# A table of steps for every task of the scans, 24 pooled B products, single gathers

## The edit

The rules that gave tasks their steps (offsets before and after a unit or a batch) are replaced by one table, `AT`, with a step for every task; many tasks move by one to three steps, and `FIRST` has another order. GpSimd makes the B product of chunk 1 in 24 units in place of 29: units 2, 7, 9, 15, 20, 25 and 28 go to VectorE, 30 and 31 come to GpSimd. The B loads have a step of their own in each batch, and quarter 1 can wait for either engine. A gather task now fetches one tile of rows, not two (or four, in the last case).

```diff
-B_LOAD_AT = (27, 27, 29, 30)
-X_AT = (0, 23, 22, 22)
-GATHER_AT, SILU_ROWS_AT = (58, 79, 100), (62, 85, 105)
-AFTER = dict(TA=1, UA=2, UC=2, GA=1, XA=1, EV=1, BA=1, OM=2,
-             XS=1, XM=1, XR=2, XP=2, XN=3)
-BEFORE = dict(D=8, DX=7, DE=6, DP=6, DW=5, DM=3)
...
+POOLED_UNITS = (1, 3, 4, 5, 6, 8, 10, 11, 12, 13, 14, 16, 17, 18, 19, 21, 22, 23, 24, 26, 27, 29, 30, 31)
+B_LOAD_AT = ((26, 28, 29, 29), (29, 30, 27, 29), (30, 31, 27, 31))
+AT = {
...
+    "X": (23, 53, 86),
+    "XM": (24, 54, 87),
+    "XR": (25, 55, 88),
+    "XN": (25, 56, 89),
+    "D": (2, 7, 15, 25, 30, 40, 49, 56, 63, 72, 80, 88, 91, 103, 110),
+    "DX": (3, 7, 17, 25, 31, 41, 49, 58, 64, 73, 80, 90, 95, 105, 110),
+    "DP": (5, 10, 17, 27, 30, 43, 50, 57, 65, 75, 80, 91, 98, 107, 111),
+    "DW": (5, 12, 18, 27, 35, 43, 52, 59, 66, 75, 82, 92, 99, 107, 114),
+    "DM": (5, 13, 21, 29, 38, 46, 53, 61, 69, 78, 85, 94, 102, 109, 117),
+    "E": (13, 14, 18, 22, 24, 27, 30, 31, 33, 40, 43, 44, 47, 52, 56),
+    "EV": (14, 16, 20, 22, 26, 28, 31, 32, 34, 40, 44, 47, 48, 53, 57),
+    "FG": (57, 57, 78, 80, 98, 100, 102, 104),
+    "SF": (61, 84, 109),
...
+}
+FIRST = ("UA", "OA", "G", "LG", "XM", "FG", "BE", "E", "CH", "DP", "DE", "XS", "X", "XR", "B", "OF", "D", "OL",
+         "XP", "OM", "XN", "UC", "XT", "BL", "OQ", "SU", "EV", "GA", "DX", "RO", "U", "RP", "DW", "T", "RT", "LN",
+         "SC", "O", "OP", "BA", "TA", "DM", "Y", "XA", "OR")
...
+    for kind, steps in AT.items():
+        for task, q in zip(tasks_of(kind), steps):
+            put(q, *task)
...
 def pooled(q):
-    return CH <= q < CHUNKS - 2 * CH and q % CH == POOLED
+    return q % CH == POOLED and q // CH in POOLED_UNITS
...
                 if which == 0:
+                    if b:
+                        sp.wait_ge(wb_done, on_vector(last + 1))
                     if b and c == POOLED:
                         sp.wait_ge(pb_done, on_gpsimd(last + 1))
-                    elif b:
-                        sp.wait_ge(wb_done, on_vector(last + 1))
...
-                    if b + 1 < BATCHES and r == B_LOAD_AT[c]:
+                    if b + 1 < BATCHES and r == B_LOAD_AT[b][c]:
                         load_bc(b + 1, c, 0)
...
                         if b == 1:
-                            pool.wait_ge(out_done, TB * b)
+                            pool.wait_ge(out_done, tt + 1)
...
-                        for tt in range(TB):
-                            tile = TB * b + tt
-                            pool.indirect_dma_start(rows_of(b, tt), None, ys,
...
+                        tile = TB * b + tt
+                        pool.indirect_dma_start(rows_of(b, tt), None, ys,
...
```

More of the change, by code:

```diff
@@ L90 @@
 SUM = 2
-U_AT = ((), (2, 4, 9, 20), (0, 3, 6, 19), (3, 15, 17, 18))
-G_AT = ((3, 4), (6, 8, 11, 19), (1, 4, 10, 18), (4, 6, 13, 17))
-X_AT = (0, 23, 22, 22)
-SILU_AT = (6, 23, 21, 21)
-E_AT = (13, 15, 18, 21, 25, 27, 30, 31, 34, 39, 42, 45, 48, 52, 56)
-O_AT = ((60, 65, 74, 75), (84, 87, 90, 101), (107, 113, 119, 121))
-GATHER_AT, SILU_ROWS_AT = (58, 79, 100), (62, 85, 105)
-LAST_O_AT = (116, 125)
-AFTER = dict(TA=1, UA=2, UC=2, GA=1, XA=1, EV=1, BA=1, OM=2,
-             XS=1, XM=1, XR=2, XP=2, XN=3)
@@ new lines, with tasks_of @@
+B_LOAD_AT = ((26, 28, 29, 29), (29, 30, 27, 29), (30, 31, 27, 31))
+AT = {
[43 rows of a table added]
+}
+FIRST = ("UA", "OA", "G", "LG", "XM", "FG", "BE", "E", "CH", "DP", "DE", "XS", "X", "XR", "B", "OF", "D", "OL",
+         "XP", "OM", "XN", "UC", "XT", "BL", "OQ", "SU", "EV", "GA", "DX", "RO", "U", "RP", "DW", "T", "RT", "LN",
+         "SC", "O", "OP", "BA", "TA", "DM", "Y", "XA", "OR")
+LAST = CHUNKS + SUM + 3
+def tasks_of(kind):
+    pairs, late = range(1, PAIRS), range(BP, PAIRS)
+    tiles = [(b, g) for b in range(BATCHES) for g in range(GJ)]
+    halves = [(b, tt, h) for b in range(BATCHES - 1) for tt in range(TB) for h in range(2)]
+    if kind in ("D", "DX", "DE", "DP", "DW", "DM"):
+        return [(kind, p) for p in pairs]
+    if kind in ("U", "UA", "UC", "SU"):
+        return [(kind, p) for p in late]
+    if kind in ("X", "XS", "XM", "XR", "XP", "XN"):
+        return [(kind, b) for b in range(1, BATCHES)]
+    if kind in ("XT", "XA", "E", "EV"):
+        return [(kind, k) for k in range(ETILES)]
+    if kind in ("G", "GA"):
+        return [(kind,) + t for t in tiles if t not in ((0, 0), (0, 1))]
+    if kind in ("O", "OM"):
+        return [(kind,) + t for t in halves]
+    if kind == "OA":
+        return [(kind, b, tt) for b, tt, h in halves if h]
+    if kind == "FG":
+        return [(kind, b, tt) for b in range(BATCHES) for tt in range(TB)]
+    if kind in ("CH", "RT", "RO", "RP", "OR", "OF"):
+        return [(kind,)]
+    if kind == "OQ":
+        return [(kind, 1), (kind, 0)]
+    count = {"Y": UNITS, "B": PAIRS - 1, "BA": PAIRS - 1, "SG": BATCHES, "SF": BATCHES - 1, "SC": TT}.get(kind, 2)
+    return [(kind, n) for n in range(count)]
@@ L567, in _ @@
                     if t[0] == "FG":
-                        b = t[1]
+                        _, b, tt = t
                         if b == 0:
@@ L572, in _ @@
                         if b == 1:
-                            pool.wait_ge(out_done, TB * b)
+                            pool.wait_ge(out_done, tt + 1)
                         if b == 2:
                             pool.wait_ge(y_taken, JT * (b + 1))
-                        for tt in range(TB):
-                            tile = TB * b + tt
-                            pool.indirect_dma_start(rows_of(b, tt), None, ys,
-                                                    bass.IndirectOffsetOnAxis(ap=slot[:, tile:tile + 1], axis=0)
-                                                    ).then_inc(l_fg[tile], 16)
+                        tile = TB * b + tt
+                        pool.indirect_dma_start(rows_of(b, tt), None, ys,
+                                                bass.IndirectOffsetOnAxis(ap=slot[:, tile:tile + 1], axis=0)
+                                                ).then_inc(l_fg[tile], 16)
                     if t[0] == "OA":
```

## What the kernel has to compute

```python
xn = layernorm(x)                                   # x: (4, 256, 512)
u, gate = split(xn @ W_in.T)                        # 1024 channels each
u = silu(causal_conv4(u) + conv_b)
dt, B, C = split(u @ Wx.T, [32, 48]); each rms-normalised
delta = softplus(dt @ Wdt.T + dt_bias)
for t in range(256):                                # per channel d, state n
    state = exp(delta[t] * A) * state + (delta[t] * u[t]) * B[t]
    y[t]  = sum_n(state * C[t])
s = ((y + u * D) * silu(gate)) @ W_out.T
g = silu(xn @ expert_w[e].T + expert_b[e])          # e = argmax of the router, per token
out = x + s * g
```

## Baseline

| | before |
|---|---|
| time, median of 3 | 562.8 us |
| the profiled execution's own time | 564.37 us |
| its span in the trace | 562.3 us |
| VectorE (DVE) busy | 490.5 us, 87% |
| TensorE (PE) busy | 458.1 us, 81% |
| GpSimd (POOL) busy | 434.0 us, 77% |
| ScalarE (ACT) busy | 362.1 us, 64% |
| DVE waits in front of its scans, in total | 15.8 us |
| POOL waits for scans, in front of the C products | 57.8 us |

### One profiled run, no edit

The page is one execution under the profiler, slowest core; times in us unless marked ns, Lnnn a source line. Parts: engine busy times, 40 slices in busy tenths (PEclk is TensorE's granted clock), DMA queues, the critical chain, the costliest instruction groups (busy, mean ns, idle before and its releaser), DMA issues. The chain is left out here.

```text
span 562.3 us, 7030 instructions
## 1 busy us (share of the span) xinstructions
PE 458.1 (81%) x2192; PEld 336.4 (60%) x2192; DVE 490.5 (87%) x469; ACT 362.1 (64%) x798; POOL 434.0 (77%) x226
## 2 busy tenths in 40 slices
PE   6989898799859899989777788989785667587786
PEld 5766556556536567565546666767565555574654
DVE  4779899899948789999899899996889995998992
ACT  2472748677936666678867959575956866775530
POOL 1036639999756469899959999998679999999670
PEclk9976998999959999999997889899978785887889
DMA  8548302666307972345018400030015221000010
GB/s 273 232 126 341 116 35 78 241 216 218 132 2 220 381 259 94 131 156 221 19 45 310 152 20 0 1 93 2 0 60 188 73 76 56 0 2 19 2 56 37
DMA packets 21332, 65.85 MB, mean 117 GB/s; under 512 B 2768, under 2 KB 3024, under 8 KB 19120
## 3 DMA queue, kind: packets, MB, share of 16 engines
q1 hardware_dynamic: 18192, 56.50, 28.6%
q0 software_dynamic: 2256, 8.13, 4.1%
q10 hardware_dynamic: 848, 0.79, 0.5%
HBM read 53.22 MB, written 12.19 MB: 116 GB/s over the span
## 5 line engine op out<-in xcount | busy, mean ns | idle before, releaser
L515 POOL TENSOR_TENSOR st<-st,cb 128x1024 f32<-128x1024 f32 x127 | 297.8, 2359 | 70.5 <-DVE st L827 57.8
L827 DVE TENSOR_TENSOR_SCAN st<-dA,st 128x1024 f32<-128x1024 f32 x128 | 290.4, 2277 | 15.8 <-ACT dA L617 10.2
L617 ACT ACTIVATE dA<-dl,ch 128x255 f32<-128x255 f32 x512 | 212.7, 465 | 44.7 <-DVE st L827 44.0
L1045 PE MATMUL yp<-cst,st 128*128 128x128 f32 x1024 | 147.4, 302 | 10.5 <-POOL st L515 10.5
L1045 PEld LDWEIGHTS yp<-cst,st 128*128 128x128 f32 x1024 | 134.0, 158 | 22.2 <-POOL st L515 14.2
L816 DVE TENSOR_TENSOR st<-wp,bb 128x1024 f32<-128x1024 f32 x99 | 118.5, 1197 | 3.8 <-issue 3.6
L1042 PE MATMUL mp<-shared,yd 128*128 128x256 f32 (+1 forms) x224 | 66.1, 451 | 11.1 <-ACT yd L733 5.7
L506 POOL TENSOR_TENSOR st<-wsb,bb 128x1024 f32<-128x1024 f32 x29 | 68.4, 2357 | 4.7 <-PE yp L1045 4.7
L1042 PE MATMUL mp<-wg,xnt 128*128 128x512 f32 x128 | 61.7, 627 | 3.8 <-DVE ur L861 2.4
L1042 PEld LDWEIGHTS mp<-shared,yd 128*128 128x128 f32 x224 | 45.6, 210 | 25.9 <-issue 11.9
L1042 PE MATMUL mp<-shared,xgt 128*128 128x512 f32 x120 | 56.3, 613 | 3.9 <-DMA ebr<-in_exp_b 2.3
(11 more groups left out here) (124 smaller groups left out, 413.6 us busy)
## 6 DMA issues: line engine op xcount, KB each, us to landing
shared<-in_exp_w SPq DMA_DIRECT2D x15, 1024.0 KB, 5.3
cb<-bc_by_state SPq DMA_DIRECT2D x16, 512.0 KB, 5.6
bb<-bc_by_state SPq DMA_DIRECT2D x15, 512.0 KB, 5.0
tokens_by_expert<-xr POOLq DMA_DIRECT2D x1, 3840.0 KB, 13.4
xg<-tokens_by_expert SPq DMA_DIRECT2D x15, 256.0 KB, 5.3
ebr<-in_exp_b SPq DMA_DIRECT2D x15, 256.0 KB, 6.7
expert_rows<-yr SPq DMA_DIRECT2D x15, 256.0 KB, 2.1
shared<-in_x SPq DMA_DIRECT2D x8, 256.0 KB, 8.2
```

The source lines that it names most:

```text
L515: nc.gpsimd.tensor_tensor(st[:, q % R_STATE, :], st[:, q % R_STATE, :], cb[:, c * CW:(c + 1) * CW], ALU.mult).then_inc(cm_done, 1)
L617: last = nc.scalar.activation(dA[q % 2][:, n * STEPS + 1:(n + 1) * STEPS], dl[:, i % R_DELTA, 1:STEPS], ACT.Exp, scale=ch[:, j, at:at + 1])
L827: nc.vector.tensor_tensor_scan(st[:, q % R_STATE, :], dA[q % 2][:, :], st[:, q % R_STATE, :], 0.0, ALU.mult, ALU.add).then_inc(scan_done, 1)
L1045: return nc.tensor.matmul(o, src, ident, is_transpose=True, start=start, stop=stop, skip_group_check=True)
```

## Timing with the edit

The edit saved 4.7% of the run time.

| | before | after |
|---|---|---|
| time, median | 562.85 us (4 runs) | 535.83 us (4 runs, 534.96 to 538.87) |
| ratio after to before | | 0.9525, 95% interval 0.9486 to 0.9564 |
| the profiled execution's own time, and its span | 564.37, 562.3 us | 534.96, 533.2 us |
| VectorE busy | 490.5 us | 495.0 us |
| VectorE idle (span less busy) | 71.8 us | 38.2 us |

The kernel became 27 us faster. VectorE has 4.5 us more to do (its products 6.3 us more, the rest a little less), and stands idle for 33.6 us less.

The account below looks back on a forecast made before the run. VectorE was taken to bound the scans. Five products added 6.0 us; the stall before batch 1 gave back 7, the gathers 3.5, other retimed tasks 0.5: about -5 us, so 558 us, range 549 to 567.

Parts of the forecast that it names:

- the stall before batch 1: TensorE held at batch 1's delta matmul, VectorE losing 4.12 us at ygt and 4.87 at yr; 6 to 8 us back.
- other retimed tasks 0 to 2 us back: All retimed tasks besides the stall before batch 1 and the gathers; 0 to 2 us back, estimated from small gaps.
- Five products cost 6.0 us: Five B products added to VectorE along the scans, where it is seldom idle, at 1.197 us each: 6.0 us more.
- The gathers give back 3 to 4 us: Last batch: four gathers in a row on GpSimd made a scan wait 4.18 us; singly, 3 to 4 us back.
- The way to the slower side: B loads of batches 2 and 3: VectorE loses 4 us at each boundary, half the stall gains lost; about 571 us.

## Review

### Why the prediction was right in direction and five times too small

The prediction was 558 us, 5 us less than before, range 549 to 567. Measured: 535.8 us, 27 us less. Of its terms only the stall before batch 1 came as priced, and the direction rested on it; two others were wrong, and the largest was put at 0.5 us.

**The main cause.** VectorE's idle time fell from 71.8 to 38.2 us, while its work grew by 4.5 us. The table of steps took away waits all along the scans and behind them: nine waits of more than 2 us in four groups of its instructions held 33.1 us, and the longest wait left in these groups is 1.63 us. Where waits were followed back, an in-order engine stood at a task whose input was not ready or whose bank in PSUM was still held, or had other work ahead of what was due. The steps hang together: with the old steps of the projections alone put back, the kernel took 560.1 us; with those of the experts and the routing alone, 557.5 us. In both, new stalls came up that neither kernel has, so these runs do not price the parts. With the 29 products on GpSimd put back the kernel took 546.5 us, so the rest of the change gains 16 of the 27 us without the move of products.

**The step that failed: "other retimed tasks 0 to 2 us back".** The prediction counted three waits (4.12 and 4.87 us of the stall before batch 1, 4.18 us in front of one scan) and put the rest at 0.5 us, "from small gaps". But the rest was the larger part, and its gaps were not small: of VectorE's waits before the change, 15.8 us stood in front of scans, 12.0 in front of the gated sum, 9.1 in front of the expert tile and 5.9 in front of the convolution, together 42.8 us; after it 10.0 us. The three waits counted hold 13.2 of the 42.8, and six others of 2.15 to 4.48 us hold 19.9. One of these, the 4.48 us, stands behind the last scan; the sum had no term for the end, which became 3.4 us shorter. By units of four scans, the scans took 25.7 us less: 6.8 in the unit of the stall, 4.6 in the two units around the wait of 4.18 us, and 14.2 net in the others.

The row "15.8 <-ACT dA L617 10.2" was on the page, and ScalarE, which it names, was busy for 64% of the span only. At two of these waits the trace shows a late input and not a full engine: ScalarE had itself stood 3.22 us for a gate matmul just before the delta and the exp that the scan at 58.51 waited 3.68 us for, and 4.85 us for a delta matmul before those of the scan at 420.14:

```profile
54.30 0.60 ACT L722 ACTIVATE gt<-mp 128x512 f32<-128x512 f32 x1 [3.22 <-PE mp L1042]
...
416.99 0.84 ACT L768 ACTIVATE spx<-mp,ch 128x256 f32<-128x256 f32 x2 [4.85 <-PE mp L1042]
```

**"Five products cost 6.0 us": wrong in sign.** The prediction took it that VectorE is seldom idle along the scans, where it was idle for 46.1 of 503.7 us, and counted nothing for the relief of GpSimd. The same set of units moved in the kernel before gave 561.1 us (ratio 0.9948, interval 0.9913 to 0.9983); moved after three steps had been mended, 549.2 in place of 554.4 us; put back in the changed kernel, 546.5 in place of 535.8 us. VectorE pays 1.2 us a product, but GpSimd is freed of 2.4 us. With 29 products in the changed kernel scans waited 9.4 us for products of GpSimd, with 24 of them 0.2 us. In the last batch GpSimd, and not VectorE, had the most to do: over units 24 to 30 (a unit is four scans) it was busy for 92.8 us in the kernel before against VectorE's 91.4, in the changed one 90.1 against 91.8. Its busy share does not show this: from 448 to 506 us it is 97% in the kernel before and 98% in the changed one. That C products and state sums behind a product are held too is likely and not shown apart. The prediction had read the 4.18 us in front of one scan and priced it as the gathers' doing.

**"The gathers give back 3 to 4 us": wrong.** The new gather steps alone in the kernel before took 562.0 us, a ratio of 0.9992; the last four put together again in the changed kernel, 536.5 us. With single gathers the one wait went and others of up to 2.7 us came, 6.1 us in all in place of 5.4, since GpSimd had as much to do as before. With the 24 products alone moved in the kernel before, the four gathers still in a row, the wait of 4.18 us was 0.9. It belonged to the load, not to the row of gathers.

**"The stall before batch 1 gives back 6 to 8 of 9 us": right.** Two steps changed in the kernel before, the normalisation one step earlier (and behind the task that feeds it) and the delta matmul one later, gave 556.6 us, 6.4 us less; the unit took 18.9 us in place of 25.8. Part of the 9 us was not waiting for the normalisation but the clock, for TensorE came out of its idle time at half of it. The view by stretches of the kernel before (stretch, length, busy us of PE, PEld, DVE, ACT and POOL with counts, granted clock, DMA share, GB/s):

```profile
150.00:155.00 5.00, 2.77 (x16) 1.46 (x14) 3.64 (x3) 4.78 (x12) 2.74 (x3) 1.00 0.45 169
155.00:160.00 5.00, 0.00 (x0) 0.00 (x0) 4.97 (x6) 0.83 (x2) 3.71 (x2) 0.51 0.00 0
...
165.00:168.00 3.00, 3.00 (x5) 1.25 (x5) 0.42 (x1) 2.54 (x6) 2.71 (x2) 0.50 0.00 0
...
170.50:174.00 3.50, 3.50 (x26) 2.78 (x24) 3.50 (x3) 3.12 (x8) 0.53 (x1) 1.00 0.50 152
```

After the idle stretch from 155 us the granted clock is 0.50, the level of 1.2 GHz, and the eight expert matmuls that start at 164.90 take 5.50 us; in the changed kernel, where it is 1.00, the eight at 150.94 take 3.70 us. VectorE's 4.87 us in front of `yr` was a wait for those matmuls, so about 1.8 us of it is the clock's, an estimate from these two times.

**The way to the slower side did not come.** The B loads of the later batches, feared for 4 us at each boundary, cost VectorE 1.2 us of waiting in all.

**What adds up.** In the kernel before, the two steps gave 6.4 us, one step of a convolution on top of them 2.3 (within the noise, though its unit shortened by 3 us), the 24 products then 5.2 and the new steps of the end 2.9 (within the noise, though the time after the last scan fell by 2.4 us), to 546.3 us, which is 16.3 us less than the kernel before beside it. At the end TensorE had stood in 16 output matmuls when the last state sums fell due. Timeline of the kernel before:

```profile
541.01 8.68 PE L1042 MATMUL mp<-shared,yd 128*128 128x512 f32 x16 [2.23 <-ACT yd L733]
...
549.53 0.38 PE L1045 MATMUL yp<-cst,ud 128*128 128x128 f32 x2
```

The sums of the last unit began at 549.53, 4.0 us after the start of the last scan (545.51). In the changed kernel the sums begin 0.6 us after the start of the last scan, and the matmuls ahead of them, of which these are the last two, are done in time:

```profile
519.56 1.02 PE L1045 MATMUL mp<-shared,yd 128*128 128x512 f32 x2
519.80 2.26 DVE L830 TENSOR_TENSOR_SCAN st<-dA,st 128x1024 f32<-128x1024 f32 x1
...
520.42 0.38 PE L1048 MATMUL yp<-cst,ud 128*128 128x128 f32 x2
```

**What stays open.** The other 10.5 us are not traced to parts. Between the kernel with these four parts and the changed one the units differ by up to 3 us, some either way, 7.7 us in all. Which of the remaining steps matter cannot be read off single changes, since a part moved alone can cost more than it gives: the normalisation and delta chains with the new order, alone, made the kernel 6.8 us slower than before. The new order within a step and the new steps of the B loads were not tried alone.

### What to carry to other kernels

Where one engine sets the pace, list all its waits, longest first, and add them up by what ended them before pricing a new schedule: here the three that were looked at held 13.2 of 42.8 us, and six more were over 2 us each. Moving work onto the pacing engine costs its duration only if the engine relieved was not what it waited for; compare what the two have to do over the same scans (92.8 against 91.4 us here), not their busy shares, for the helper was 97 and 98% busy in the last stretch of the two kernels. Where the helper has the more to do, moving its tasks about within it only moved the wait. In a plan with in-order engines and few shared buffers, judge steps together with who holds the buffer before: a step moved alone is no test of it.

### What the runs showed of the hardware

Two of TensorE's stalls were charged twice, the second time by its clock: the one before batch 1, shown above, and one more. In the changed kernel with the old projection steps (view by stretches, columns as in that of the kernel before) it stood idle from 80 to 88 us, at a granted clock of 0.59 and then 0.50, and went on at 0.50:

```profile
80.00:84.00 4.00, 0.00 (x0) 0.00 (x0) 3.69 (x11) 3.97 (x3) 1.11 (x1) 0.59 0.00 0
84.00:88.00 4.00, 0.00 (x0) 0.00 (x0) 4.00 (x9) 2.27 (x6) 3.71 (x3) 0.50 0.34 131
88.00:90.00 2.00, 1.91 (x3) 0.88 (x4) 2.00 (x3) 0.00 (x0) 1.60 (x2) 0.50 0.34 131
...
92.00:94.00 2.00, 2.00 (x12) 1.30 (x11) 1.87 (x1) 0.60 (x1) 1.84 (x2) 1.00 0.00 0
```

The eight gate matmuls after it took 5.11 us, and eight of the same shape at clock 1.00, later in that trace, 3.60 us. The Trainium skill, in "TensorE: Matmul & The Clock Gate", section "What's actually happening", has two states of this clock, the lower one by default and after idleness; by that, the trace agrees. The same page, section "A second HAM failure mode: psum-queue depth-cycling", tells of a kernel that loses throughput as it goes round its PSUM banks, because short idle times between matmul groups make the clock fall and rise again. The wait of 9.24 us for a bank, after which the clock was 0.50, is of that kind, but it is one long wait; short ones, and what they do to the clock, were not looked at here.

GpSimd's product took 2357 to 2367 ns against VectorE's 1197 to 1200 in the main traces, a factor of 1.97. The Trainium skill, "GPSIMD Engine Reference", section "4.1 Engine selection", advises VectorE for elementwise work on a tile and puts GpSimd at about twice the time for two inputs; the factor agrees. Five products fewer on GpSimd made the kernel 1.1 to 10.7 us faster here, but no run has fewer than 24 there.
